# Attention probabilities scaled on GpSimd before their transposition, in an eight-core attention and expert kernel

**Profile.** One profiled execution on the slowest core, in us unless ns is written; L12 is line 12 of the kernel. 1 busy time (PEld: TensorE's weight loads), 2 busy tenths in 40 slices (PEclk: granted clock), 3 DMA queues, 4 the chain that ended last, 5 costly groups with the idle time before them and its releaser, 6 DMA issues. The chain is left out here.

```text
span 149.4 us, 2903 instructions; the slowest of 8 cores (145.9 to 149.4 us)
## 1 busy us (share of the span) xinstructions
PE 136.5 (91%) x1008; PEld 114.7 (77%) x1008; DVE 105.9 (71%) x259; ACT 91.8 (61%) x245; POOL 54.7 (37%) x84
## 2 busy tenths in 40 slices
PE   5786487999999999999999999999999989999993
PEld 5665476779798777886787678768789878899892
DVE  0879748787886967858794568658818999938921
ACT  3027077796969778889658778588722762228500
POOL 3318810504126080080129700003705570839700
PEclk9999659999999999999999999999999999999999
DMA  3999700000000000000000000000000000000011
GB/s 104 212 264 270 239 0 4 2 2 0 4 0 0 0 0 2 4 0 0 4 2 0 0 0 4 2 0 0 4 0 0 0 4 0 0 0 4 0 37 37
DMA packets 5311, 4.52 MB, mean 30 GB/s; under 512 B 816, under 2 KB 4272, under 8 KB 5296
## 3 DMA queue, kind: packets, MB, share of 16 engines
q1 hardware_dynamic: 4608, 3.94, 9.4%
q10 hardware_dynamic: 688, 0.39, 1.0%
HBM read 4.07 MB, written 0.26 MB: 29 GB/s over the span
## 5 line engine op out<-in xcount | busy, mean ns | idle before, releaser
L814 ACT ACTIVATE probs<-psum,neg_max 128x128 f32<-128x128 f32 (+3 forms) x64 | 33.1, 524 | 14.8 <-DVE neg_max L517 14.8
L517 DVE TENSOR_REDUCE neg_max<-psum 128x2 f32<-128x256 f32 (+3 forms) x32 | 26.4, 824 | 18.2 <-PE psum L1025 12.3
L1014 PE MATMUL psum<-k_hi,q_split 128*128 128x256 f32 (+2 forms) x64 | 24.4, 389 | 3.3 <-DVE q_split L472 2.5
L824 ACT ACTIVATE probs_T<-psum 128x256 f32<-128x256 f32 (+3 forms) x32 | 22.5, 704 | 5.1 <-PE psum L1040 4.9
L1040 PE MATMUL psum<-ident,probs 128*128 128x128 f32 x160 | 23.1, 275 | 0.6 <-ACT probs_T L824 0.6
L1016 PE MATMUL psum<-k_lo,q_split 128*128 128x256 f32 (+2 forms) x64 | 21.1, 337 | 0.0
L1076 PE MATMUL psum<-probs_T,v 128*64 128x256 f32 (+1 forms) x192 | 20.8, 352 | 0.0
L1040 PEld LDWEIGHTS psum<-ident,probs 128*128 128x128 f32 x160 | 18.4, 142 | 1.9 <-issue 1.2
L302 POOL TENSOR_TENSOR q_rot<-q_cos,q_sin 128x256 f32<-128x256 f32 x6 | 5.0, 841 | 38.5 <-DVE q_sin L462 38.5
L1076 PEld LDWEIGHTS psum<-probs_T,v 128*64 128x64 f32 x192 | 12.4, 136 | 7.3 <-issue 2.7
L1014 PEld LDWEIGHTS psum<-k_hi,q_split 128*128 128x128 f32 x64 | 13.2, 206 | 6.1 <-issue 4.5
(11 more groups left out here) (179 smaller groups left out, 315.2 us busy)
## 6 DMA issues: line engine op xcount, KB each, us to landing
rope_k<-in_rope_k SPq DMA_DIRECT2D x1, 512.0 KB, 6.3
wo<-in_wo SPq DMA_DIRECT2D x1, 512.0 KB, 8.0
wq<-in_wq SPq DMA_DIRECT2D x1, 256.0 KB, 6.6
w_gate<-in_w_gate SPq DMA_DIRECT2D x1, 256.0 KB, 5.7
w_up<-in_w_up SPq DMA_DIRECT2D x1, 256.0 KB, 6.1
b_gate<-in_b_gate SPq DMA_DIRECT2D x1, 256.0 KB, 6.2
b_up<-in_b_up SPq DMA_DIRECT2D x1, 256.0 KB, 5.8
w_down<-in_w_down SPq DMA_DIRECT2D x1, 256.0 KB, 6.0
```

The lines of the kernel that those rows point to most:

```text
L517: nc.vector.tensor_reduce(out=neg_max[:, s, :], in_=scores(n)[:, :, 0:(i + 1) * P], op=ALU.max, axis=AX.X, negate=True).then_inc(max_ready, 1)
L814: nc.scalar.activation(probs[s][:, h, 0:(i + 1) * P], scores(n)[:, h, 0:(i + 1) * P], ACT.Exp, bias=neg_max[:, s, h:h + 1], accum_out=row_ ...
L824: nc.scalar.activation(probs_T[r % 2][:, 2 * p:2 * p + 2, 0:i + 1, l * P:(l + 1) * P], turned(m).rearrange("p h (j q) -> p h j q", q=P), A ...
L1014: nc.tensor.matmul(out, q, k_hi[:, 0:seen_keys(i)], start=h == 0 or not together, stop=False, skip_group_check=True)
```

**Timings so far.**

| what | before |
|---|---|
| median time of 3 runs | 150.38 us (149.77 to 150.99) |
| the profiled execution's own time | 151.09 us |
| its span on the slowest core | 149.4 us |
| TensorE matmuls busy | 136.5 us, 91% |
| VectorE busy | 105.9 us, 71% |
| ScalarE busy | 91.8 us, 61% |
| GpSimd busy | 54.7 us, 37% |
| GpSimd rotation of a round's queries, its two operations (L302, L303) | 0.84 and 0.73 us each, x6 |
| GpSimd idle ahead of a rotation (L302) | 38.5 us in all 6, longest 8.1 us |
| ScalarE copy of the inverses (L832), VectorE broadcast (L529) | 0.60 and 0.42 us each |
| last transposition of the inverses, at 107.67 us (L1059) | 0.66 us |

**Computes.**

```python
q, k, v = x @ Wq, *split(x @ Wkv)          # after a layer norm; 16 heads of 64
q, k = rope(q) * 64 ** -0.5, rope(k)
sim = where(causal, -max, einsum('bhid,bjd->bhij', q, k))
attn = softmax(sim - max(sim, -1), axis=-1)
x = x + einsum('bhij,bjd->bhid', attn, v) @ Wo
x = x + experts(layernorm(x))              # top 2 of 8, low-rank updates
```

**Modification.** The probabilities are multiplied in place by their row's inverse on GpSimd, step by step, before they are transposed. The broadcast, the transpositions and the copy of the inverses are left out, and the mixed heads are copied instead of multiplied. The rotation of the next queries comes after the scaling of a round's first step, and the halves of each weight split are placed between the scalings.

```diff
+            def scale_probs(n):
+                r, s, l, p, i = step_of(n)
+                pool.wait_ge(inv_ready, n + 1)
+                for h in range(2):
+                    at = probs[s][:, h, 0:(i + 1) * P]
+                    pool.tensor_scalar(at, at, row_inv[r % 2][:, s, h:h + 1], None, ALU.mult) \
+                        .then_inc(probs_scaled, 1)
...
-            for r in range(1, ROUNDS):
-                if r + 1 < ROUNDS:
+            for n in range(STEPS):
+                r, s, l, p, i = step_of(n)
+                scale_probs(n)
+                if s == 0 and 1 <= r < ROUNDS - 1:
                     rotate(r + 1)
-
-                for n in range((r - 1) * len(cut_names) // (ROUNDS - 1), r * len(cut_names) // (ROUNDS - 1)):
-                    split_weights(cut_names[n], n + 1)
-                if r == COUPLES + 1:
+                if r == COUPLES + 1 and s == 2:
                     roots(1, tiles(0), 3)
+
+                cut, low = divmod(3 * (r - 1) + s - 1, 2)
+                if r >= 1 and s >= 1 and cut < len(cut_names):
+                    if low:
+                        split_weights(cut_names[cut], cut + 1)
+                    else:
+                        round_weights(cut_names[cut])
...
-            def scale_heads(r):
-
-                dve.wait_ge(inv_copied, r + 1)
+            def copy_heads(r):
+
                 dve.wait_ge(heads_in_psum, r + 1)
-                nc.vector.tensor_tensor(heads_T[:, :], mixed, inv_wide[:, :], ALU.mult).then_inc(heads_T_ready, 1)
+                nc.vector.tensor_copy(heads_T[:, :], mixed).then_inc(heads_T_ready, 1)
...
-                if s == 0 and r >= 1:
-                    widen_inverse(r - 1)
...
-            scale_heads(ROUNDS - 2)
+            row_reciprocal(STEPS - 1)
+            copy_heads(ROUNDS - 2)
             shares(0)
-            row_reciprocal(STEPS - 1)
-            widen_inverse(ROUNDS - 1)
...
-                if s == 1 and r >= 1:
-                    copy_inverse(r - 1)
...
             def turn_probs(m):
                 r, s, l, p, i = step_of(m)
-                pe.wait_ge(exp_done, 2 * m + 2)
+                pe.wait_ge(probs_scaled, 2 * m + 2)
...
-                if s == 1 and r >= 1:
-                    widen_inverse(r - 1)
```

More of the change, by code:

```diff
@@ L130, in layer @@
         probs_T = [sb(f"probs_T{k}", [P, 4, NT, HS]) for k in range(2)]
-        inv_rows = sb("inv_rows", [P, ROUND_STEPS * 2, DH])
-        inv_wide = sb("inv_wide", [P, S])
         heads_T = sb("heads_T", [P, S])
@@ L187, in layer @@
         first_queries = [queries[:, 0:HS], xnT_ps[:, 0:HS]]
-        inv_ps = [psum[:, 3 if r < COUPLES - 1 else 6, :] for r in range(ROUNDS)]
         projected = [psum[:, 1 if r == 1 else 6, :] for r in range(ROUNDS)]
@@ L230, in layer @@
             "q_in_psum", "q_scaled", "q_rotated", "q_turned", "q_high", "q_ready"))
[L231 to L234, removed]
+        scores_ready, max_ready, exp_done, inv_ready, probs_scaled, probs_turned, probs_T_ready = (
+            sem(n) for n in ("scores_ready", "max_ready", "exp_done", "inv_ready", "probs_scaled", "probs_turned",
+                             "probs_T_ready"))
+        heads_in_psum, heads_T_ready, wo_done, x_added = (sem(n) for n in (
+            "heads_in_psum", "heads_T_ready", "wo_done", "x_added"))
         xn2_ready, x2T_in_psum, x2T_ready, x2_high, x2_ready = (sem(n) for n in (
@@ L334, in rotate_late_keys, with round_weights, split_weights @@
                     .then_inc(k_ready, 1)
-            def split_weights(n, count):
+            def scale_probs(n):
[5 more added lines that the diff above has]
+                        .then_inc(probs_scaled, 1)
+            def round_weights(n):
                 pool.wait_ge(expert_loaded[n], 16)
                 pool.tensor_copy(w_hi[n][:, :], w_raw[n][:, :]).then_inc(w_high, 1)
+            def split_weights(n, count):
                 pool.wait_ge(w_high, count)
@@ L523, in row_reciprocal @@
                 nc.vector.reciprocal(row_inv[r % 2][:, s, :], row_sum[:, s, :]).then_inc(inv_ready, 1)
[L525 to L530, removed]
             def add_to_x(r):
@@ L683, in _ @@
                 if s == 0 and r >= 2:
-                    scale_heads(r - 2)
+                    copy_heads(r - 2)
                 row_max(n)
@@ L718, in _ @@
                     split_ranks(0)
-            scale_heads(ROUNDS - 2)
+            row_reciprocal(STEPS - 1)
+            copy_heads(ROUNDS - 2)
             shares(0)
-            row_reciprocal(STEPS - 1)
-            widen_inverse(ROUNDS - 1)
             add_to_x(ROUNDS - 2)
             mask_inputs(0)
-            scale_heads(ROUNDS - 1)
+            copy_heads(ROUNDS - 1)
             hide(0, 0)
@@ L827, in copy_turned @@
                     .then_inc(probs_T_ready, 1)
[L829 to L832, removed]
             def copy_normalised(a):
@@ L923, in _ @@
             copy_turned(STEPS - 1)
-            copy_inverse(ROUNDS - 1)
             gate(0, 0)
@@ L985, in transpose_queries @@
                 pe.wait_ge(q_rotated, r + 3 if r > 0 else 2)
-                if r > COUPLES:
-                    pe.wait_ge(inv_copied, r - 1)
                 if r == 1:
@@ L1005, in score @@
                 wait_reuse(pe, exp_done, 2 * (n - (2 if r < COUPLES else 1)))
-                if n == COUPLES * ROUND_STEPS + 1:
-                    pe.wait_ge(inv_copied, COUPLES - 1)
                 together = r < COUPLES
@@ L1042, in turn_probs @@
                 last.then_inc(probs_turned, 1)
[L1044 to L1062, removed]
             def mix_values(r, p):
@@ L1124, in rank_inputs @@
                 pe.wait_ge(x2_ready, a + 1)
-                pe.wait_ge(inv_copied, ROUNDS - 1 + a)
+                if a == 0:
+                    pe.wait_ge(logits_ready, 1)
+                else:
+                    pe.wait_ge(share_T_ready, 1)
                 for m, n in enumerate(("a_gate", "a_up")):
```

**After the run.** Slower: a run takes 21.6% more time than it did.

| | before | after |
|---|---|---|
| median time | 150.69 us (149.77 to 151.21, 4 runs) | 183.28 us (183.09 to 183.40, 4 runs) |
| ratio | | 1.216, 95% interval 1.211 to 1.222 |
| span of the slowest core | 149.4 us | 181.4 us |
| TensorE matmuls busy | 136.5 us | 144.9 us, in 32 instructions fewer |
| VectorE, ScalarE busy | 105.9, 91.8 us | 103.9, 89.0 us |

The kernel became 32.6 us slower; the forecast of 155.5 us was 5.1 over the 150.4 measured before it, so this is over six times as much.

The account below looks back on a forecast made before the run. Bound by one loop over TensorE, VectorE and ScalarE, TensorE almost gapless in the first four rounds. Delays of 3.0 + 1.8 less 0.5 gave +4.3 us, more if scaling exceeds the cast's rate; forecast 155.5 us, range 152.0 to 160.5.

Parts of the forecast that it names:

- The forecast's own terms: Later query transpositions in three rounds of each half, 3.0 + 1.8 us, less 0.5 at the end of attention: +4.3 us.
- upper bound: GpSimd scaling at the two-input operation's 1.27 us; it then also queues behind the weight splits, for about +11 us.
- a scaled block like a cast: GpSimd's scaling of two blocks per step, priced at 0.29 us for 128 columns and 0.61 for 512.
- The scaling itself has slack: Scaled probabilities on GpSimd are wanted only one step of scores later, so the scaling itself was given slack.
- The rotation's later place: Next queries' rotation on GpSimd behind the round's first scaling: query transpositions 1.0 us later per first-half round, 0.6 per second-half.
- What the removal gives: Per round 0.47 us of TensorE, 0.60 of ScalarE, 0.42 of VectorE, the last two mostly idle-filling; 0.5 back at attention's end.
- the other side: Slack in next scores and maxima makes up TensorE's delay; only 0.47 us in three rounds and 0.5 count: 148.5; faster 0.12.

**Why the prediction was wrong.**

The forecast was slower, 155.5 us with at most 160.5; the direction held and the size did not. Measured were 183.3 us, 32.6 over before. The forecast's own terms add up to 154.7 (4.3 over 150.4), and the 11 us that it names for a scaled block at its upper bound to 161.4, beyond the end of its range.

**The main cause of the outcome** is the price of the multiplication on GpSimd. It took 1.58 us for 512 columns and 69.0 us in all; with copies in its place, every wait and place kept and the heads left undivided, the blocks took 27.3 us and the kernel 155.8 us, so 27.5 of the 32.6 us are the price (24.7 when the rotation and the roots go first in both).

**The step that failed** is the one that priced a scaled block like a cast, 0.61 us for 512 columns, with the two-input product's 1.27 as the upper bound. Measured were 1.58, beyond the bound. The row of a copy does not price a multiplication, though both read one tensor: the cost is in the form of instruction. With a constant for the per-row inverse a block still took 1.51 us, and with a tensor product against the repeated inverse 1.05. The Trainium skill, "GPSIMD Engine Reference", section "Engine selection", calls one-input work on GpSimd roughly line-rate. The copy's 0.85 ns for each further column agrees; this multiplication's 2.54 ns does not, and the measurement decides.

**The second step that failed** is the size given to the upper bound, 11 us over before. A block of 1.05 us, cheaper than that bound, already cost 13.6. The prediction followed single steps through GpSimd and never added its work up. In the change as made round 5 gives GpSimd 11.1 us of scaling, 1.4 of rotation, 2.5 of weight splits and 0.7 of roots, 15.8 us against a round of 13.7 us before the change: GpSimd alone no longer fits, and the round took 24.9 us. The sum is a warning and not a price. With a product of two tensors for each multiplication (164.5 us in all) the same round holds 12.1 us of GpSimd work, which would fit, and it took 19.2 us with GpSimd busy in 13.8 of them, as a scaling can't start before its inverses are there. Time against total scaling work of the whole kernel: 27.3 us gave 155.8, 44.8 gave 164.5, 63.9 gave 177.5 (one execution) and 69.0 gave 183.3. Each further microsecond of GpSimd cost about 0.5 us in the first interval, 0.7 in the second, and 1.1 in the last, which one execution can't fix closely.

**"The scaling itself has slack"** was wrong at this price: TensorE waited 12.5 us for scaled blocks. With copies TensorE's weight loads waited 3.4 us for them. But with the transpositions no longer waiting for GpSimd's multiplications, and these still executed, the kernel was only 3.2 us faster (180.1), since the wait for the rotation grew from 11.5 to 18.9 us. TensorE meets GpSimd's lateness wherever it next needs something from it.

**The rotation's later place**, that of the next queries behind the scaling of a round's first step, was the right mechanism. It was priced at 4.8 us gross and 4.3 net for a scaling at the cast's rate. With copies the kernel was 4.8 us over before, and with the rotation and the roots then put ahead of the copies, 1.7 us under. So the order is worth 6.6 us at that rate. That the net nearly agrees is partly luck: the order was put too low by 1.8 us and what the removal gives by 1.2, with opposite signs. At the real price the order cost 9.4 us (173.9 with the rotation and the roots ahead of the multiplications), and the rotation came later than forecast: in round 5 GpSimd began the scaling ahead of it 1.8 us after its inverses were ready, with older work still to do, a queue that the prediction named for its upper bound alone.

**Left out** were the roots of the second norm, which the change also put behind a scaling. VectorE stood 3.9 us for them and 1.9 with copies, and no term of the forecast's sum held them. What they cost apart from the rotation no run shows.

**What the removal gives** was put at 0.5 us, and at about 2 us in the case that was named as the other side, where no later rotation counts. The kernel with copies and with the rotation and the roots first was 1.7 us faster than before (ratio 0.991, 0.988 to 0.994), a net value that still holds the cost of the longer way over GpSimd. The 0.47 us that the forecast took for four transpositions is the row of their weight loads; the matmuls beside it took 0.60. So taking the inverses' transpositions, copies and broadcasts away does free time, but little, and this showed only with a block at 0.62 us for 512 columns, which none of the three multiplications tried on GpSimd reached.

**A part not foreseen** is TensorE's clock. TensorE idled more and was then granted less. Four-microsecond stretches of round 5 in the kernel after (TensorE busy, granted clock as a share of 2.4 GHz):

```profile
84.00:88.00 4.00, 1.09 (x7) 0.99 0.00 0
88.00:92.00 4.00, 4.00 (x24) 0.58 0.00 0
92.00:96.00 4.00, 4.00 (x35) 1.00 0.00 0
```

After a stretch in which TensorE worked 1.09 us it ran mostly at the lower level. The four query transpositions took 0.94 us against 0.61 in a round before the change, the next six of probabilities 1.49 against 0.85, the sixteen value products 2.45 against 1.74: 1.7 us in this round. The Trainium skill, "TensorE: Matmul & The Clock Gate", Part 1, has the two levels, 1.2 and 2.4 GHz, and ties the lower to idleness; this trace agrees. It goes with the waits: with copies the slowest core's mean was 0.978 against 0.925 after and 0.976 before. The same 976 matmuls kept TensorE busy for 136.1 us with copies and for 144.9 in the change. So 8.8 us is a rough estimate of what the lower clock added to TensorE's busy time; how much of it lies in the 27.5 us no run separates.

**What to carry to other kernels.**

Price an operation by a row of the same form of instruction on the same engine; where there is none, say so and let the range hold a factor of 2.5, as between copy and multiplication here. When an idle engine is given work in every step, add up all of its work in a round and set it against the round, before following single waits. Where it does not fit, expect a loss far beyond single delays; where it does, follow the waits all the same, as with the tensor products a sum that fits made round 5 take 19.2 us in place of 13.7. And look at everything that stands behind the new work in that engine's order: two short operations, the rotation and the roots, cost 6.6 to 9.4 us here.

**What the runs showed of the hardware.**

- On GpSimd, f32 in SBUF, 128 partitions, in place: a copy took 0.292 us for 128 columns and 0.620 for 512, a multiplication by a constant 0.530 and 1.505, by a per-row operand 0.603 and 1.580.
- A product of two tensors was faster than that: 0.402 and 1.046 us with the second operand one value repeated along the row (1.68 ns per further column), while a weight split of two full tensors took 0.46 and 1.27 (2.11 ns). The Trainium skill, "GPSIMD Engine Reference", section "Elementwise — side-by-side cycle accounting", gives about 2.6 cycles of 1.2 GHz per element for a sum of two tensors, 2.2 ns by our estimate; the weight split agrees, the repeated operand is below it.
